# Heads, third norm, shared branch, routing and experts merged into one block, with a new order of PE's work

## The edit

Both stages become one function, `stage_late`, with one block and no barrier. To share PSUM, the feed-forward part's banks are taken over from the heads' by waits on single semaphores. The order of every engine's program is written anew. On PE, all eight pieces `hidden(0, mt)`, the tiles `shared(0)` to `shared(3)` and six pieces `hidden(1, mt)` now stand before the first pick; between the last pick and the first turning of rows stands `shared(6)` alone. The picks contract over 8 rows and no longer over 128, so the four tables that DVE blanked before are not blanked. DVE makes the high half of four hidden pieces, GpSimd all low halves; the weights of the shared branch and of the first experts are loaded earlier (the buffers of two of them change places); the bias of the shared branch is added tile by tile. The diff, cut to its core:

```diff
-                sp.wait_ge(s["multiplied"], UNITS - 1)
+                sp.wait_ge(s["multiplied"], UNITS - 3)
                 sp.dma_start(g.sh1_raw[:, :, :], dram["sh1"]).then_inc(g.sh1_in, 16)
-                sp.wait_ge(s["multiplied"], UNITS)
+                sp.wait_ge(s["multiplied"], UNITS - 2)
                 sp.dma_start(g.sh2_raw[:, :, :], dram["sh2"]).then_inc(g.sh2_in, 16)
-                sp.wait_ge(g.places_clear, 16 * (E + 1))
...
+                sp.wait_ge(s["multiplied"], UNITS - 1)
                 for i in range(2):
                     weights1(i, i)
                     weights2(i, i)
+                sp.wait_ge(s["turned"], UNITS)
                 sp.dma_start(b2[:, :, :], dram["fc2_b"][None, :, :].broadcast_to([P, E, D])).then_inc(b2_in, 16)
...
                 def hidden(half, mt):
                     u = half * MT + mt
-                    if u >= 2:
-                        pe.wait_ge(s["gelu_ok"], u - 1)
+                    if mt == 0:
+                        pe.wait_ge(o["nTl_ok"], 2 * half + 2)
+                    if half == 0 and mt % 2 == 0:
+                        pe.wait_ge(o["shl_ok"], mt // 2 + 1)
+                    pe.wait_ge(*((w["gelu_ok"], u - 1) if u >= 2 else (s["ol_ok"], UNITS - 1 + u)))
                     for kt in range(KT):
                         mm = three_passes(pe, pH[u % 2][:, :], [a[:, kt, mt * P:(mt + 1) * P] for a in sh1],
                                           [a[:, kt, half * TOKH:(half + 1) * TOKH] for a in g.nT], kt == 0, kt == KT - 1)
-                    mm.then_inc(s["h_done"], 1)
+                    mm.then_inc(w["h_done"], 1)
 
                 def shared(t):
-                    if t >= 2:
-                        pe.wait_ge(s["y_ok"], t - 1)
+                    pe.wait_ge(*((w["y_ok"], t - 1) if t >= 2 else (o["nTl_ok"], B)))
                     for mt in range(MT):
+                        if t == 0 and mt % 2 == 0:
+                            pe.wait_ge(o["shl_ok"], 5 + mt // 2)
                         if t % 4 == 0:
-                            pe.wait_ge(s["hl2_ok" if t else "hl_ok"], mt + 1)
+                            pe.wait_ge(w["hl_ok"], t // 4 * MT + mt + 1)
                         mm = three_passes(pe, pY[t % 2][:, 0:D], [a[:, mt, t % 4 * P:(t % 4 + 1) * P] for a in h],
                                           [a[:, mt, :] for a in sh2], mt == 0, mt == MT - 1)
-                    mm.then_inc(s["y_done"], 1)
+                    mm.then_inc(w["y_done"], 1)
 
                 def pick(u):
 
                     t, k = u // 2, u % 2
                     if u >= 2:
-                        pe.wait_ge(s["ranked"], u - 1)
+                        pe.wait_ge(w["ranked"], u - 1)
                     for n in range(2):
                         cols = slice(n * 512, (n + 1) * 512)
-                        one = hotT[:, k, t * P:(t + 1) * P]
-                        pe.matmul(pR[u % 2][:, cols], one, ownT[0][:, cols], start=True, stop=False)
-                        mm = pe.matmul(pR[u % 2][:, cols], one, ownT[1][:, cols], start=False, stop=True)
-                    mm.then_inc(s["picked"], 1)
-
-
-                for half in range(2):
+                        one = hotT[0:E, k, t * P:(t + 1) * P]
+                        pe.matmul(pR[u % 2][:, cols], one, ownT[0][0:E, cols], start=True, stop=False)
+                        mm = pe.matmul(pR[u % 2][:, cols], one, ownT[1][0:E, cols], start=False, stop=True)
+                    mm.then_inc(w["picked"], 1)
+
+                def gate(half):
+                    pe.wait_ge(o["nTl_ok"], 2 * half + 2)
+                    if half == 0:
+                        pe.wait_ge(o["gatel_ok"], 1)
+                        pe.wait_ge(o["x_ok"], PART)
                     for kt in range(KT):
-                        mm = three_passes(pe, pR[0][0:E, half * 512:(half + 1) * 512], [a[:, kt, :] for a in g.gate],
-                                          [a[:, kt, half * 512:(half + 1) * 512] for a in g.nT], kt == 0, kt == KT - 1)
-                mm.then_inc(s["gated"], 1)
-                hidden(0, 0)
-                pe.wait_ge(s["zT_ok"], 1)
-                for t in range(TT):
-                    mm = pe.transpose(pR[1][:, t * E:(t + 1) * E], zT[:, t * P:(t + 1) * P], g.ident[0:E, 0:E])
-                mm.then_inc(s["z_turned"], 1)
-                for mt in range(1, 5):
-                    hidden(0, mt)
-                pe.wait_ge(s["own_ok"], 1)
-                for t in range(TT):
-                    mm = pe.transpose(pR[0][0:E, t * P:(t + 1) * P], own2[:, t, :], g.ident[:, :])
-                mm.then_inc(s["own_turned"], 1)
-                for k in range(2):
+                        mm = three_passes(pe, pR[0][0:E, half * 512:(half + 1) * 512], [part[:, kt, :] for part in g.gate],
+                                          [part[:, kt, half * 512:(half + 1) * 512] for part in g.nT], kt == 0, kt == KT - 1)
+                    mm.then_inc(w["gated"], 1)
+
+                def turn_hot(k):
+                    pe.wait_ge(*((w["hotT_ok"], k) if k else (w["neg_ok"], 1)))
                     for t in range(TT):
                         mm = pe.transpose(pR[1][0:E, t * P:(t + 1) * P], hot[:, t, k, :], g.ident[:, :])
-                    mm.then_inc(s["hot_turned"], 1)
-                    if k == 0:
-                        hidden(0, 5)
-                    pe.wait_ge(s["hotT_ok"], k + 1)
-                pe.wait_ge(s["ownTl_ok"], 1)
-                for u in range(2):
-                    pick(u)
-
-                hidden(0, 6)
-                pick(2)
-                hidden(0, 7)
-                pick(3)
-                pick(4)
-                for t in range(4):
-                    shared(t)
-                    pick(5 + 2 * t)
-                    pick(6 + 2 * t)
-                for mt in range(MT):
-                    hidden(1, mt)
-                    if 13 + mt < 2 * TT:
-                        pick(13 + mt)
-
-                def turn(i, e):
+                    mm.then_inc(w["hot_turned"], 1)
+
...
+                for piece in range(B):
+                    project(0, piece)
+                for k in range(UNITS):
+                    score(k)
+                    if k >= 1:
+                        turn(k - 1)
+                    if k >= 2:
+                        multiply(k - 2)
+                    if k < UNITS - B:
+                        project(k // B + 1, k % B)
+                    else:
+                        if k == UNITS - B:
+                            pe.wait_ge(s["qk_ok"], UNITS)
+                        mix(k - (UNITS - B), FIRST)
+                for t in (0, 1):
+                    mix(t, REST)
+                turn(UNITS - 1)
+                multiply(UNITS - 2)
+                pe.wait_ge(s["biased"], 2 * IT * UNITS)
+                mix(4, FIRST)
+                for t in (2, 3):
+                    mix(t, REST)
+                multiply(UNITS - 1)
+                mix(5, FIRST)
+                for t in (4, 5):
+                    mix(t, REST)
+                turn_n3(0)
+                mix(6, FIRST)
+                turn_n3(1)
+                mix(7, FIRST)
+                for t in (6, 7):
+                    mix(t, REST)
+                turn_n3(2)
+                gate(0)
+                for mt in range(3):
+                    hidden(0, mt)
+                turn_n3(3)
+                hidden(0, 3)
+                gate(1)
+                hidden(0, 4)
+                pe.wait_ge(w["zT_ok"], 1)
+                pe.wait_ge(o["x_ok"], TT)
+                for t in range(TT):
+                    mm = pe.transpose(pR[1][:, t * E:(t + 1) * E], zT[:, t * P:(t + 1) * P], g.ident[0:E, 0:E])
+                mm.then_inc(w["z_turned"], 1)
+                for mt in range(5, MT):
+                    hidden(0, mt)
+                for t in range(4):
                     shared(t)
-                pe.wait_ge(s["ranked"], 2 * TT)
-                turn(0, 0)
-                shared(TT - 2)
-                pe.wait_ge(s["gelu_ok"], HALVES * MT)
+                for mt in range(4):
+                    hidden(1, mt)
+                pe.wait_ge(w["own_ok"], 1)
+                for t in range(TT):
+                    mm = pe.transpose(pR[0][0:E, t * P:(t + 1) * P], any_[:, t, :], g.ident[:, :])
+                mm.then_inc(w["own_turned"], 1)
+                turn_hot(0)
+                hidden(1, 4)
+                turn_hot(1)
+                hidden(1, 5)
+                pe.wait_ge(w["hotT_ok"], 2)
+                pe.wait_ge(w["ownTl_ok"], 1)
+                for u in range(2):
+                    pick(u)
+                hidden(1, 6)
+                for u in range(2, 4):
+                    pick(u)
+                hidden(1, 7)
+                for u in range(4, 8):
+                    pick(u)
+                shared(4)
+                for u in range(8, 10):
+                    pick(u)
+                shared(5)
```

(248 more changed lines are left out.)

704 lines of the change are left out of this document (284 added, 420 removed).

## What the kernel has to compute

```python
# self-attention (16 heads of 64), out-projection and residual
dots = jnp.einsum('bhid,bhjd->bhij', q, k) * scale + _rel_bias(rel_emb, n)[None]
attn = jax.nn.softmax(dots, axis=-1)
out = jnp.einsum('bhij,bhjd->bhid', attn, v)
x = x + (out.transpose(0, 2, 1, 3).reshape(b, n, h * d) @ Wo + bo)
# third norm (xf = layernorm(x)), routing
z = xf @ proj_w.T + proj_b
s = jax.nn.sigmoid(z) + expert_bias
probs = jax.nn.softmax(jnp.log(jnp.clip(s, 1e-12)), axis=-1)
topk_w, topk_idx = jax.lax.top_k(probs, 2)
topk_w = topk_w / jnp.clip(topk_w.sum(-1, keepdims=True), 1e-12)
# each expert keeps the cap = 320 pairs of largest weight
kept_w, kept_pair = jax.lax.top_k(wmat, cap)
xe = xf[kept_tok]
h = gelu(jnp.einsum('ecd,ehd->ech', xe, fc1_w) + fc1_b[:, None, :])
oe = jnp.einsum('ech,edh->ecd', h, fc2_w) + fc2_b[:, None, :]
y = y.at[kept_tok].add(oe * kept_w[..., None])
# shared branch (hidden width 1024)
sh = gelu(xf @ sh1_w.T + sh1_b) @ sh2_w.T + sh2_b
x = x + sh + y
```

## The kernel as it stood

| | before |
|---|---|
| median of three runs | 642.2 us |
| the profiled execution's own time | 645.76 us |
| its span | 644.0 us |
| PE busy | 601.5 us, 93% |
| DVE busy | 369.5 us, 57% |
| ACT busy | 380.5 us, 59% |
| POOL busy | 311.7 us, 48% |

### One profiled run, no edit

How to read it: one execution, slowest core, us unless ns; L and a number is a source line. 1 busy time by engine, 2 the same in 40 slices (tenths; PEclk the granted TensorE clock), 3 DMA queues, 4 the chain that set the end, 5 groups by cost and what they waited for, 6 DMA issues and landing times. The chain is left out here.

```text
span 644.0 us, 11036 instructions
## 1 busy us (share of the span) xinstructions
PE 601.5 (93%) x3866; PEld 500.0 (78%) x3866; DVE 369.5 (57%) x1117; ACT 380.5 (59%) x756; POOL 311.7 (48%) x216
## 2 busy tenths in 40 slices
PE   7999999999999999989999999999645999999984
PEld 6889999998999899866666666678523798898974
DVE  3455554563565457317676776763448687276871
ACT  4667666664777464328888888863334507366640
POOL 4878657966696564100000110100673474258994
PEclk9999999999999999999999999999858999999996
DMA  7947774676542500010111111602031032358623
GB/s 259 396 160 195 202 183 145 169 186 174 166 152 91 164 0 18 17 55 25 39 58 59 58 58 51 226 2 92 41 119 78 0 108 91 128 140 210 172 34 41
DMA packets 35316, 73.45 MB, mean 114 GB/s; under 512 B 4128, under 2 KB 13728, under 8 KB 34752
## 3 DMA queue, kind: packets, MB, share of 16 engines
q1 hardware_dynamic: 31552, 68.03, 34.1%
q0 software_dynamic: 3712, 4.75, 4.3%
HBM read 58.73 MB, written 14.03 MB: 113 GB/s over the span
## 5 line engine op out<-in xcount | busy, mean ns | idle before, releaser
L632 POOL TENSOR_TENSOR front_cNl<-front_rawN,front_cNh 128x1024 fp32r<-128x1024 f32 x32 | 76.5, 2394 | 33.3 <-ACT front_cNh L477 33.3
L624 POOL TENSOR_TENSOR front_cTl<-front_rawT,front_cTh 128x1024 fp32r<-128x1024 f32 x31 | 73.9, 2390 | 32.0 <-ACT front_cTh L468 32.0
L1078 ACT ACTIVATE all_lent<-all_lent,heads_negmax 128x256 f32<-128x256 f32 x128 | 63.5, 498 | 24.5 <-DVE heads_negmax L1213 24.5
L81 PE MATMUL front_pO<-front_cNh,front_pth 128*128 128x256 f32 x256 | 77.4, 302 | 0.0
L493 ACT ACTIVATE front_pth<-front_ring 128x512 fp32r<-128x512 f32 x64 | 38.1, 596 | 63.5 <-PE front_ring L285 63.1
L1213 DVE CUSTOM_DVE_ANT_0 all_lent<-heads_pS,heads_bias 128x256 f32<-128x256 f32 x128 | 46.6, 420 | 49.7 <-PE heads_pS L984 49.7
L83 PE MATMUL front_pO<-front_cNh,front_ptl 128*128 128x256 f32 x256 | 72.4, 283 | 0.0
L82 PE MATMUL front_pO<-front_cNl,front_pth 128*128 128x256 f32 x256 | 72.3, 282 | 0.0
L729 DVE TENSOR_TENSOR front_ptl<-front_ring,front_pth 128x512 fp32r<-128x512 f32 x64 | 43.9, 686 | 38.1 <-ACT front_pth L493 38.1
L1469 POOL DMA_INDIRECT out<-ffn_junk,exp_index x24 | 44.5, 1855 | 29.6 <-DVE ffn_junk L1845 24.3
L81 PE MATMUL front_pS<-front_cTh,front_qh 128*128 128x512 f32 x126 | 50.6, 402 | 1.5 <-DVE front_cTl L829 1.5
(11 more groups left out here) (274 smaller groups left out, 1706.4 us busy)
## 6 DMA issues: line engine op xcount, KB each, us to landing
front_rawT<-ctxT SPq DMA_DIRECT2D x32, 512.0 KB, 6.0
front_rawN<-ctxN SPq DMA_DIRECT2D x32, 512.0 KB, 4.3
bias_table<-front_table SPq DMA_DIRECT2D x8, 512.0 KB, 6.8
all_room<-fc SPq DMA_DIRECT2D x8, 512.0 KB, 4.0
all_small<-fc SPq DMA_DIRECT2D x8, 512.0 KB, 3.8
heads_bias<-bias_table SPq DMA_DIRECT2D x8, 384.0 KB, 3.4
places<-heads_zeros SPq DMA_DIRECT2D x8, 325.0 KB, 6.0
all_room<-places SPq DMA_DIRECT2D x8, 260.0 KB, 3.3
```

The lines of the kernel that those rows point to most:

```text
L81: pe.matmul(out, lhs[0], rhs[0], start=start, stop=False)
L624: pool.tensor_tensor(lo, rawT[:, h % RING, :, :], hi.bitcast(F32), ALU.subtract).then_inc(s["cTl_ok"] if st else first_l[half], 1)
L632: pool.tensor_tensor(lo, rawN[:, h % RING, :, :], hi.bitcast(F32), ALU.subtract).then_inc(s["cNl_ok"], 1)
L1078: act.activation(prob[u % 2][:, a, :], prob[u % 2][:, a, :], ACT.Exp, bias=negmax[:, u % 2, a:a + 1], scale=-1.0, accum_out=sums[:, u % 2, ...
```

## Expected

It took PE's waits on small-operation chains, then DVE's ranking chain, as the bound: 507 + 30 + 10.6 = 547.6 us, 2.5 us earlier, plus 1.7 us, about 4.2 us in all; predicted 638.0 us, range 629 to 647.

## On the chip

Change in run time: +3.8%.

The kernel after takes 667.8 us (median of four runs, 665.15 to 668.11) against 642.5 us for the kernel before on the same chip: 1.038 times as long, interval 1.035 to 1.041. It is slower by 25.3 us.

The account below looks back on a forecast made before the run.

Parts of the forecast that it names:

- The work moved fills the waits, and the first ranking starts near 507 us: PE ahead of the first pick: 22.9 us of moved work fills 21.0 us of waits; ranking starts near 507, not 505.35.
- Ranking takes 30 us instead of 34: DVE's ranking chain: with picks no longer spaced by four shared tiles, it takes 30 us instead of 34.
- The rows are turned 10.6 us after the last places: From ranking's end to turning the first expert's rows: 10.6 us as before, so turning comes at 547.6 us, 2.5 us earlier.
- From there on the kernel gains the 1.7 us of one shared tile less: PE after the first turning: one shared tile less, 2.86 us, of which 1.7 counted because it used to cover the rows' split.
- the filled time is given back: Ranking and the places' trip through DRAM: little PE work left to cover them, so most filled time is lost; gain about 4.2 us.
- The danger named on the other side: Before the picks: hidden pieces and shared tiles at ACT's and POOL's pace, first pick at 515, 10.6 us uncovered, time 647 us.

## Review

### Why the prediction was wrong

The main cause first. The kernel got slower by 25.3 us, and three of its own edits account for 24.6 of them: picks over 8 rows instead of 128 (7.5 us: put back to 128 rows, the new kernel took 660.3 us instead of 667.8), and, together 17.1 us, the late place of the picks in PE's order and GpSimd's work laid over DVE's routing (with 128 rows, the picks moved ahead again, and GpSimd made to wait until the routing table is ready, it took 643.25 us, 0.998 times the old kernel). The one block without a barrier, which was to bring the gain, brings none that can be measured.

In spans, the prediction came to 639.8 us (547.6 us for the first turning of rows, and 92.2 us from there to the end) and the trace to 666.0 us. The 26.2 us between them fall on four steps:

- **The work moved fills the waits, and the first ranking starts near 507 us.** It started at 518.85 us: 11.9 us. The three old waits (for the turned third norm, at the barrier, for the routing table) did go, but the pieces of the first hidden half then ran at ACT's pace (7.3 us of waits; ACT loads activation tables three times there, 1.28 us each, where the old kernel did once), and `shared(3)` waited 4.7 us for DVE. This is the step that failed first: I balanced 22.9 us of work against 21.0 us of waits as if the chains that caused them would keep their length. The routing chain, from the gate's values to the table, took 10.4 us before and 20.1 us after, because in one block GpSimd's additions of the bias and its large subtractions run beside it: operations of 0.23 us took up to 2.28 us, about as long as the GpSimd operation of 2.36 us beside each. With GpSimd held back the same operations took 0.23 us and the chain 10.8 us. The Trainium skill, page "SBUF — State Buffer", section "SBUF: two separate sides", says that DVE with two SBUF inputs and a GpSimd operation that reads SBUF share one pair of ports under an exclusive lock, and the second waits for the whole of the first; the trace agrees, 2.28 and 2.26 us beside 2.36 and 2.35 us.
- **Ranking takes 30 us instead of 34.** It took 42.1 us: 12.1 us. I took it for a chain of DVE alone and gave the change from 128 to 8 rows no price; that accounts for 8.2 us, since with 128 rows and all else new ranking takes 33.9 us. The other 3.9 us are the shortening from 34 to 30 us that I expected of the new order and that did not come: two shared tiles still stood between the picks, and with these moved behind the last pick ranking took 31.9 us. With 8 rows the granted clock fell to 0.50 from 520 to 540 us, and PE, busy 19.91 of 20 us, bounded the ranking. That it is the rows and not the order was shown in the old kernel: with only its picks cut to 8 rows it took 656.95 instead of 643.4 us, the clock fell to 0.56 with PE busy 10.00 of 10 us, and ranking took 46.7 instead of 34.1 us. The Trainium skill, page "TensorE: Matmul & The Clock Gate", Part 1, says that the gate goes by how busy PE has been recently and names the lower clock for an idle PE; here it fell in a PE that was busy all the time, so the measurement decides. Why few rows lower it, no run here shows.
- **The rows are turned 10.6 us after the last places.** They were turned 7.7 us after: 2.9 us better. I took the 10.6 us for the length of the trip, and the last part of it was PE's own work. In both kernels SyncE starts to read the rows back 4.3 us after the last places (at 543.83 and at 565.31 us). In the old one the two reads for the first expert had landed by 547.9 us at the latest (the second was issued at 544.26 us, and the slowest read of that stretch took 3.6 us), but PE worked through its shared tiles without a gap and came to turn the rows at 549.91 us. In the new one PE stood for the last 3.2 us before the rows landed.
- **From there on the kernel gains the 1.7 us of one shared tile less.** It lost: 97.3 us to the end against 92.2 predicted, 5.1 us. The old kernel took 93.9 us. PE waits 1.74 us for the split of the rows, since no shared tile stands in that gap any more, and the first layer of the first expert begins at the lower clock (572.3 to 578.7 us, 6.3 us, against 3.8 us for the next one).

What was right: that the filled time is given back, since ranking and the trip of the places follow in series whatever PE has done before. It was told as the reason for a small gain; with the first ranking 13.5 us later than in the old kernel it passed on a loss. The danger named on the other side, hidden pieces and shared tiles at the pace of ACT and GpSimd and the first pick at 515 us, was met and somewhat more (517.5 us), but its price of 647 us left no room for a ranking longer than before.

What stands ahead of the picks in PE's program matters as much as the chain. With 128 rows and GpSimd held back but the picks left late, the table lay ready from 496.05 us and PE turned it at 509.16 us: 655.5 us. With the picks early but GpSimd not held back, PE stood 9.2 us before the table: 656.3 us. Only both together gave 643.25 us. The cover by shared tiles behind the last pick was a small part: with 128 rows and that alone put back the rows were turned 4.2 us earlier, 1.9 of them gained ahead of the first ranking, and the time fell from 660.3 to 657.5 us, within the spread.

Not settled: how much of the held-back run is due to the ports and how much to taking one addition out of DVE's chain (both were changed together; of the 9.7 us by which the chain grew, the addition and its wait for GpSimd are 2.7 us and the longer operations about 7 us). Nor are the shares of the early picks and of GpSimd known apart, since together they bring far more than each alone, and the early picks came with the two shared tiles behind the last pick. The kernel with all of it put back still waits 9.1 us for gelu in the first hidden half; what an order of ACT without that would bring was not tried.

### What to carry to other kernels

A serial chain of small operations is not a fixed length: before large work is moved beside it, look whether its operations get longer beside that work (here from 0.23 to 2.28 us beside GpSimd), and start the chain's consumer as soon as its data is there, before the work that only fills time. Filling an engine's waits ahead of a serial phase gained nothing here, because that phase then had little beside it: with GpSimd held back and the picks late, PE stood idle for 12.9 of the 41.9 us from the first ranking pass to the first turning of rows, and the kernel took 655.5 us; with the picks early it stood idle for 3.8 of 45.7 us, and the kernel took 643.25 us. Fewer rows in a contraction did not make the matmul shorter here (0.38 us over 8 rows, 0.39 us over 128), and they lowered the clock of everything around it. Price every small edit of a large rewrite by itself.

### What the runs showed of the hardware

- TensorE's granted clock fell to the lower level, 1.2 GHz, while PE was busy without a gap (10.00 of 10 us in the old order at a mean of 0.56, 19.91 of 20 us in the new one at 0.50), when the picks contracted over 8 rows; with 128 rows, 120 of them zero, it stayed at 1.00 in the same place of the old kernel. The zeros that DVE wrote, four operations with 9.1 us of DVE time before, were worth 13.6 us there, the difference to the old kernel with 8-row picks.
- A DVE operation of 0.23 us took 2.28 us beside a GpSimd operation of 2.36 us, again and again (two in a row in the kernel after; four in a row, 2.26 to 2.32 us, with the picks early and GpSimd not held back), while the ranking passes, which read PSUM, kept their 1.28 us at 1024 elements a row in both kernels, with GpSimd at work beside the first of them.
